# Mask and identity of the own tile as ready bf16 constants, with the first attention's order laid anew

## The chip, the cores and the metric

The kernel runs as one program on all eight cores of one Trainium2 chip, four on each of its two dies. Every core computes its own 128 tokens and exchanges nothing with the others. The metric is the device time of the slowest core in microseconds. TensorE multiplies and writes to PSUM, VectorE (DVE), ScalarE (ACT) and GpSimd (POOL) do the elementwise work, and the queue of SyncE (SP) issues the loads.

## The reference

Two post-norm layers over x of shape (2, 512, 256). Cut to what matters here, the first attention:

```python
    x = L0_attn_x                      # (2, 512, 256); 16 heads of 16
    q, k, v = (proj(Wq), proj(Wk), proj(Wv))
    scores = jnp.einsum('bhqd,bhkd->bhqk', q, k) * scale
    causal = jnp.tril(jnp.ones((T, T), dtype=bool))
    w = jnp.where(causal, jax.nn.relu(scores - ATTN_THRESHOLD), 0.0)   # threshold -0.1
    w = w / (jnp.sum(w, axis=-1, keepdims=True) + EPS)
    out = jnp.einsum('bhqk,bhkd->bhqd', w, v)
    x = _layernorm(x + out @ Wo.T)
    x = _layernorm(x + _L0_ffn_ref(x, ...))    # Hadamard transforms around a gated FFN, 1024 wide
    x = _layernorm(x + _L1_attn_ref(x, ...))   # 32 heads of 64, window 64, rotary, softmax
    x = _layernorm(x + _L1_ffn_ref(x, ...))    # gated FFN, 1024 wide
    return x
```

## The kernel before

Each core owns 128 tokens (`OWN`) and also computes the 64 before them (`HALO`), since the second attention looks back 64; together 192 (`NA`). The first attention of these 192 needs keys of up to 512 tokens, in four tiles of 128 (`kb` 0 to 3). Tile 2 holds the halo tokens and tile 3 the core's own tokens.

The heads come in two halves `m`. Eight score steps `scores0(m, kb)` each run products for four groups `g` of heads into four PSUM banks, and each bank is read by a `relu(m, kb, g)`, which adds 0.1 and clamps at zero into `weights0_t`: groups 0 and 2 on ScalarE (L818), 1 and 3 on VectorE (L993). `pv0(m, kb)` multiplies weights with v (L458). Causality is kept in two ways. For the halo in tile 2, GpSimd multiplies the finished weights with a triangle (`mask_halo(m)`, L1227), and `pv0(m, 2)` waits for it. For the own tile, TensorE first writes a product of an identity and a mask of 0 and -1e30 into each bank (L437) and adds the scores on it (L443). Both operands are bf16 and are made by VectorE from the `later` constants (`own_mask`, L970 and L971), which are loaded only once the first v product is done.

Before the scores, `qk0` makes q and k of both halves from two k-tiles of x each (L413), `q0` and `k0` copy them to SBUF on ScalarE or VectorE (L805, L976, L799, L982), and `v0` makes v. The `early` constants hold the factors of q0, the halo triangle and which tokens are valid. Ahead of everything, `warm` runs products of zeros (L397), before the first data have landed. ScalarE needs its function table loaded once ahead of its first function; the build puts that load there.

After the last `pv0`, the sums are copied (`out_sums`), turned (`turn0`, L473), divided, turned back (`at0`), multiplied with Wo (`wo0`), normed (`ln_stats`, `ln_rows`), turned again (`xt_first`, L513), given signs (L832 on ScalarE), transformed (`hada`) and fed to the first FFN (L588). Beside all this, the FFN's down weights are transformed: GpSimd sums and subtracts them in three rounds of four pieces (`tree_piece(n, piece)`, L1219), four TensorE products `prep_down` (L547) finish it, ScalarE gives signs (`sign_down`, L850) and GpSimd scales (`scale_down`).

The order of each engine in this part is written out as a table (`FRONT_TENSOR`, `FRONT_SCALAR`, `FRONT_VECTOR`, `FRONT_GPSIMD`), and so are the PSUM banks (`FRONT_BANKS`). An engine runs its list strictly in order. A step that takes a bank waits until its last readers are done.

## Time and profile before

| what | us |
|---|---|
| median of 2 runs (116.28 and 118.98) | 117.63 |
| the profiled execution | 116.15 |
| its span on the slowest core, core 7 | 114.4 |
| spans of the eight cores | 112.6 to 114.4 |
| busy on core 7: PE, DVE, ACT, POOL | 103.1, 68.1, 54.9, 55.1 |

The span runs from the first to the last instruction of a core. The profiled execution's time is 1.75 us longer than the longest span. All times in the rows are microseconds from the start of that core's span. PE stands for TensorE, and L413 is line 413 of the kernel. In the chain that ended last, each piece is a stretch in which that engine or transfer was what everything after waited for.

### The profile page before, as it was taken

What the parts mean: (1) busy time and instruction counts of PE and PEld (TensorE: products, weight loads), DVE (VectorE), ACT (ScalarE), POOL (GpSimd) and SP (SyncE); (2) the same over time, 40 slices, a digit from 0 to 9 for tenths busy, and PEclk for the clock granted to TensorE, in tenths of its full rate; (3) what the DMA queues carried; (4) which work ended last, traced back from release to release, by engine and by line L of the source; (5) the groups of instructions that cost most, each with busy time, mean ns of one, the idle gap of its engine ahead of it and who ended that gap; (6) DMA issues with size and microseconds to landing.
All of it is one profiled execution on the core that took longest, in us unless ns stands there. A gap on an engine that the chain in (4) does not pass through costs nothing.

```text
span 114.4 us, 2745 instructions; the slowest of 8 cores (112.6 to 114.4 us)
## 1 busy us (share of the span) xinstructions
PE 103.1 (90%) x993; PEld 74.7 (65%) x993; DVE 68.1 (60%) x216; ACT 54.9 (48%) x158; POOL 55.1 (48%) x68
## 2 busy tenths in 40 slices
PE   6897999689999789999999988999999999799950
PEld 2453664334644479999658677787777887599930
DVE  5004349654336389796546999999897510654331
ACT  0008445365582723222615273999998956022200
POOL 2000999983907889833124999985763000100010
PEclk9999999999999999999999999999999999999996
DMA  2998159999999999994000000000000000000001
GB/s 79 205 241 269 44 180 206 318 307 324 327 315 314 317 352 321 347 309 183 0 0 0 6 0 3 0 6 0 9 0 6 3 0 0 6 0 0 0 0 46
DMA packets 3037, 14.41 MB, mean 126 GB/s; under 512 B 464, under 2 KB 976, under 8 KB 2000
## 3 DMA queue, kind: packets, MB, share of 16 engines
q1 hardware_dynamic: 3024, 14.24, 40.5%
q8 instruction: 8, 0.13, 0.5%
q14 instruction: 5, 0.04, 0.1%
HBM read 14.11 MB, written 0.13 MB: 125 GB/s over the span
## 4 chain that ended last, share of the span: by engine, by line
PE 59%; issue 14%; DVE 12%; ACT 4%; DMA 4%; POOL 3%; POOLq 1%; SPq 0%; DVEq 0%; ACTq 0%
PE psum L588 9%; PE psum L716 6%; PE psum L443 5%; PE psum L677 4%; DMA x_t_and_w_qk<-in_first_k 4%; PE psum L700 4%; PE psum L426 3%; PE psum L547 3%; PE psum L686 3%; PE psum L413 3%; PE psum L560 2%; PE psum L458 2%; DVE weights_t L993 2%; PE psum L619 2%; DVE scores_bounded L1173 2%
## 5 line engine op out<-in xcount | busy, mean ns | idle before, releaser
L1219 POOL TENSOR_TENSOR down_tree<-down_tree 128x512 f32<-128x512 f32 x12 | 14.9, 1271 | 10.5 <-DMA down_tree<-in_down 10.5
L1232 POOL TENSOR_TENSOR ln_rstd<-ln_mean_var,minus_half 128x1 f32<-128x1 f32 x6 | 3.3, 552 | 29.7 <-DVE ln_mean_var L1016 16.0
L914 ACT ACTIVATE probs<-scores_bounded,minus_max 128x128 f32<-128x128 f32 x32 | 12.4, 393 | 0.0
L588 PE MATMUL psum<-x_t_hadamard,ug 128*128 128x192 f32 x64 | 11.5, 328 | 0.4 <-ACT x_t_hadamard L856 0.4
L818 ACT ACTIVATE weights_t<-psum,minus_threshold 128x384 f32<-128x384 f32 (+1 forms) x16 | 8.0, 550 | 8.0 <-PE psum L443 7.9
L993 DVE TENSOR_SCALAR weights_t<-psum 128x384 f32<-128x384 f32 (+1 forms) x16 | 7.6, 517 | 6.9 <-PE psum L443 6.7
L588 PEld LDWEIGHTS psum<-x_t_hadamard,ug 128*128 128x128 f32 x64 | 10.6, 190 | 1.0 <-ACT x_t_hadamard L856 0.7
L1173 DVE CUSTOM_DVE_ANT_0 scores_bounded<-psum,tables,rms_inverse_q 128x128 f32<-128x128 f32 x32 | 9.4, 346 | 1.2 <-PE psum L677 0.9
L1247 POOL TENSOR_TENSOR w_out<-w_out,w_out_mean 128x512 f32<-128x512 f32 x8 | 8.3, 1040 | 3.3 <-DVE w_out_mean L1084 2.9
L1268 POOL TENSOR_TENSOR rms_inverse_q<-sums_q,minus_half 128x4 f32<-128x4 f32 x8 | 8.2, 1028 | 3.1 <-DVE sums_q L1164 3.1
L574 PE MATMUL psum<-x_t_layer,ug 128*128 128x128 f32 x64 | 8.5, 279 | 0.8 <-DVE x_t_layer L1048 0.7
L619 PEld LDWEIGHTS psum<-x_t_layer,w_q 128*128 128x128 f32 x64 | 7.9, 191 | 1.7 <-issue 1.5
L574 PEld LDWEIGHTS psum<-x_t_layer,ug 128*128 128x128 f32 x64 | 8.1, 191 | 1.3 <-issue 0.9
L619 PE MATMUL psum<-x_t_layer,w_q 128*128 128x128 f32 x64 | 8.8, 281 | 0.0
L443 PE MATMUL psum<-q_t_by_parity,k_t 32*128 32x384 f32 (+1 forms) x64 | 7.0, 504 | 1.3 <-ACT k_t L799 0.7
L716 PE MATMUL psum<-w_out,out_t 128*128 128x256 f32 x32 | 7.9, 386 | 0.0
L866 ACT ACTIVATE silu_gate<-psum,later_constants 128x192 f32<-128x192 f32 x8 | 3.4, 421 | 9.5 <-PE psum L588 9.5
L413 PE MATMUL psum<-x_t_and_w_qk 128*128 128x192 f32 (+1 forms) x16 | 6.6, 564 | 0.3 <-DMA x_t_and_w_qk<-in_first_k 0.3
L677 PE MATMUL psum<-k_t,roped_q 32*64 32x128 f32 x256 | 5.6, 280 | 1.2 <-DVE sums_q L1164 0.7
L874 ACT ACTIVATE silu_gate<-gate_scaled 128x128 f32<-128x128 f32 x8 | 2.4, 307 | 8.1 <-DVE gate_scaled L1064 8.1
L1179 DVE TENSOR_TENSOR probs<-probs,prob_inverse 128x512 f32<-128x512 f32 x8 | 6.1, 756 | 0.3
L1241 POOL TENSOR_TENSOR down_folded<-down_folded,later_constants 128x512 f32<-128x512 f32 x4 | 4.3, 1089 | 3.9 <-ACT down_folded L850 3.8
(155 smaller groups left out, 213.6 us busy)
## 6 DMA issues: line engine op xcount, KB each, us to landing
ug<-in_ug SPq DMA_DIRECT2D x2, 1024.0 KB, 10.2
w_out<-in_wout SPq DMA_DIRECT2D x1, 2048.0 KB, 18.8
w_q<-in_w_q SPq DMA_DIRECT2D x2, 1024.0 KB, 25.4
ug<-in_ug SPq DMA_DIRECT2D x1, 2048.0 KB, 23.5
down_tree<-in_down SPq DMA_DIRECT2D x2, 512.0 KB, 8.5
w_kv<-in_w_kv SPq DMA_DIRECT2D x1, 1024.0 KB, 20.8
down<-in_down SPq DMA_DIRECT2D x1, 1024.0 KB, 29.2
x_t_and_w_qk<-in_first_k SPq DMA_DIRECT2D x2, 288.0 KB, 5.1
```

Source lines behind the costliest of these rows:

```text
L413: mm = nc.tensor.matmul(o, w[:, kb, m * P:(m + 1) * P], x, start=kb == 0, stop=kb == KB - 1)
L443: nc.tensor.matmul(o[:, 0:2 * n], k0t[r, m, kb * P:(kb + 1) * P], q0t[r, m, :, NA - n:NA], start=kb < TT - 1, stop=True, skip_group_check= ...
L574: mm = nc.tensor.matmul(o[:, 0:OWN], ug1[:, kb, n, u, :], x2[:, kb, HALO:NA], start=kb == 0, stop=kb == KB - 1)
L588: mm = nc.tensor.matmul(o[:, (1 - u) * NA:(2 - u) * NA], ug0[:, kb, n, u, :], hx[:, kb, :], start=kb == 0, stop=kb == KB - 1)
L619: mm = nc.tensor.matmul(o[:, z * OWN:(z + 1) * OWN], w_q1[:, u, kb, z, :], x2[:, kb, HALO:NA], start=kb == 0, stop=kb == KB - 1)
L677: mm = nc.tensor.matmul(o[qb * WIN:(qb + 1) * WIN, 0:P], qt[g, u, z, qb * WIN:(qb + 1) * WIN], kt[g, u // 4, z, qb * WIN:qb * WIN + P], st ...
L716: mm = nc.tensor.matmul(o[:, 0:C], a1[:, v % 2, b * n + g, :], wout[:, 2 * u + b, :], start=False, stop=u == NU - 1 and b == 1, skip_group ...
L914: e = nc.scalar.activation(pr[:, u % 3, r, :], sm[:, u % 3, r, :], ACT.Exp, bias=negm[:, u, r:r + 1], scale=-1.0, accum_out=psum1[:, u, r: ...
L993: nc.vector.tensor_scalar(wt[:, m, kb, g, :, NA - n:NA], o[:, 0:2 * n].rearrange("p (a q) -> p a q", a=2), -ATTN_THRESHOLD, 0.0, ALU.add, ...
L1173: nc.vector.tensor_tensor_reduce(sm[:, u % 3, r, :], o[:, 0:P], near, rq[:, u, r:r + 1], 3e38, ALU.add, ALU.min, negm[:, u, r:r + 1]).then ...
L1219: nc.gpsimd.tensor_tensor(o[:, :, z], a[:, :, 0], a[:, :, 1], ALU.subtract if z else ALU.add).then_inc(tree_done, 1)
L1247: nc.gpsimd.tensor_tensor(w, w, wout_mean[:, 2 * i:2 * i + 2].rearrange("p (b c) -> p b c", c=1).to_broadcast([P, 2, C]), ALU.subtract).th ...
```

## The change

The mask and the identity of the own tile are made on the host, as bf16, packed two to a float32 word, and come as 128 more columns of the `early` constants; the `later` ones lose the 128 columns of the triangle they were made from. VectorE's two steps and their semaphore are gone. `warm` runs nine products of zeros instead of six. The order tables and the bank tables are laid anew: head half 0 and key tile 0 come first, ScalarE starts with k's copy and not q's, GpSimd's second halo mask stands two tree pieces earlier, and the halo comes ahead of the own tile in the layer norm.

```diff
@@ FRONT_BANKS, RING
-    "q0": (4, 5),
-    "k0": (3, 2),
-    "v0": (3, 5),
+    "q0": (4, 2),
+    "k0": (5, 3),
+    "v0": (2, 5),
...
-    "xt_first": ((1,), (2, 5)),
+    "xt_first": ((5,), (4, 2)),
...
@@ FRONT_TENSOR
-    ("q0", 1, 0), ("q0", 0, 0), ("k0", 0, 0), ("k0", 1, 0), ("q0", 1, 1), ("q0", 0, 1), ("k0", 0, 1), ("k0", 1, 1),
+    ("q0", 0, 0), ("q0", 1, 0), ("k0", 0, 0), ("k0", 1, 0), ("q0", 0, 1), ("q0", 1, 1), ("k0", 0, 1), ("k0", 1, 1),
...
-    ("prep_down", 1), ("prep_down", 2), ("prep_down", 3), ("xt_first", 1, 1), ("xt_first", 1, 0), ("xt_first", 0, 0),
+    ("prep_down", 1), ("prep_down", 2), ("prep_down", 3), ("xt_first", 0, 0), ("xt_first", 1, 1), ("xt_first", 1, 0),
...
-WARM = (6, 3)
+WARM = (9, 3)
...
-        early = keep("early_constants", [TT + HALO + 2])
+        early = keep("early_constants", [TT + HALO + 2 + P])
...
-        later = keep("later_constants", [2 * P + KB + NI + 2 * NI + C + 2 * P])
+        later_keys, eye = (early[:, TT + HALO + 2 + h * HALO:TT + HALO + 2 + (h + 1) * HALO].bitcast(BF16) for h in range(2))
+        later = keep("later_constants", [2 * P + KB + NI + 2 * NI + C + P])
...
-            later_keys = place(s, "own_keys_masked", [P], BF16)
-            eye = place(s, "eye_bf16", [P], BF16)
...
-                    pe.wait_ge(mask0_set, 2)
+                    load_wait(pe, "early")
...
-            def own_mask():
-
-                load_wait(dve, "later")
-                nc.vector.tensor_copy(eye[:], ident).then_inc(mask0_set, 1)
-                nc.vector.tensor_scalar(later_keys[:], tri, -1.0, MASKED, ALU.add, ALU.mult).then_inc(mask0_set, 1)
-
...
+    own = np.concatenate([np.where(tri > 0, f(0), -f(MASKED)), np.eye(P, dtype=f)], axis=1).astype(f)
+
+    words = np.ascontiguousarray((own.view(np.uint32) >> 16).astype(np.uint16)).view(np.uint32).view(f)
+    early = np.concatenate([valid, tri_halo, parity, words], axis=1)
```

ScalarE's first instructions, before. What is named with "waits" is what must have happened first.

```order
L805 ACT_TABLE_LOAD [waits bank5_full]
L805 ACTIVATE q_t_by_parity<-psum,early_constants 128x192 [waits in_early]
L805 ACTIVATE q_t_by_parity<-psum,early_constants 128x192
L799 COPY k_t<-psum 128x512 [waits bank3_full]
L818 ACTIVATE weights_t<-psum,minus_threshold 128x384 [waits bank1_full,bias_set]
L818 ACTIVATE weights_t<-psum,minus_threshold 128x384 [waits bank4_full,bias_set]
```

The same after the change (its lines are numbered two lower here).

```order
L797 ACT_TABLE_LOAD
L797 COPY k_t<-psum 128x512 [waits bank5_full]
L803 ACTIVATE q_t_by_parity<-psum,early_constants 128x192 [waits bank2_full,in_early]
L803 ACTIVATE q_t_by_parity<-psum,early_constants 128x192
L816 ACTIVATE weights_t<-psum,minus_threshold 128x384 [waits bank1_full,bias_set]
L816 ACTIVATE weights_t<-psum,minus_threshold 128x384 [waits bank4_full,bias_set]
```

The k copy now stands ahead of the two of q, and the table load waits for no bank.

VectorE ahead of the own tile, before: the two steps that make the identity and the mask stand between two pairs of weight copies.

```order
L987 COPY v_and_ones<-psum 128x32x16 [waits bank5_full,v0_zeroed]
L993 TENSOR_SCALAR weights_t<-psum 128x384 [waits bank2_full]
L993 TENSOR_SCALAR weights_t<-psum 128x384 [waits bank0_full]
L970 CAST eye_bf<-later_constants 128x128 [waits in_later]
L971 TENSOR_SCALAR own_keys_masked<-later_constants 128x128
L993 TENSOR_SCALAR weights_t<-psum 128x384 [waits bank5_full]
L993 TENSOR_SCALAR weights_t<-psum 128x384 [waits bank2_full]
```

The same place after the change.

```order
L979 COPY v_and_ones<-psum 128x32x16 [waits bank5_full,v0_zeroed]
L985 TENSOR_SCALAR weights_t<-psum 128x384 [waits bank1_full]
L985 TENSOR_SCALAR weights_t<-psum 128x384 [waits bank4_full]
L985 TENSOR_SCALAR weights_t<-psum 128x384 [waits bank5_full]
L985 TENSOR_SCALAR weights_t<-psum 128x384 [waits bank1_full]
```

The cast and the mask are gone, and the weight copies follow one another.

ScalarE at the end of the weights, before: the sums of head half 0 (bank 6) were copied ahead of the last eight weight copies, of which the last four stand here.

```order
L823 COPY out_sums_t<-psum 128x384 [waits bank6_full]
L795 COPY psum<-x_rows 128x128 [waits bank6_emptied,in_x_rows]
L818 ACTIVATE weights_t<-psum,minus_threshold 128x384 [waits bank5_full,bias_set]
L818 ACTIVATE weights_t<-psum,minus_threshold 128x384 [waits bank3_full,bias_set]
L818 ACTIVATE weights_t<-psum,minus_threshold 128x2x128 [waits bank1_full,bias_set]
L818 ACTIVATE weights_t<-psum,minus_threshold 128x2x128 [waits bank5_full,bias_set]
L823 COPY out_sums_t<-psum 128x384 [waits bank7_full]
L795 COPY psum<-x_rows 128x256 [waits bank7_emptied,in_x_rows]
```

The same after the change.

```order
L816 ACTIVATE weights_t<-psum,minus_threshold 128x384 [waits bank5_full,bias_set]
L816 ACTIVATE weights_t<-psum,minus_threshold 128x384 [waits bank3_full,bias_set]
L816 ACTIVATE weights_t<-psum,minus_threshold 128x2x128 [waits bank0_full,bias_set]
L821 COPY out_sums_t<-psum 128x384 [waits bank6_full]
L816 ACTIVATE weights_t<-psum,minus_threshold 128x2x128 [waits bank5_full,bias_set]
L793 COPY psum<-x_rows 128x128 [waits bank6_emptied,in_x_rows]
L821 COPY out_sums_t<-psum 128x384 [waits bank7_full]
L777 ACT_TABLE_LOAD
```

The copy of half 0's sums now stands between the last two weight copies.

## Rows read from the trace of the kernel before

**Rows 1.** Lengths of the cores: span, mean granted TensorE clock.

```profile
core 1: 112.6 us, clock 0.993
...
core 7: 114.4 us, clock 0.992
```

**Rows 2.** Timeline of TensorE, core 1, then core 7: start, length, engine, line, tiles.

```profile
39.60 1.57 PE L588 MATMUL psum<-x_t_hadamard,ug 128*128 128x192 f32 x8 [0.42 <-ACT x_t_hadamard L856]
...
41.29 0.59 PE L588 MATMUL psum<-x_t_hadamard,ug 128*128 128x192 f32 x2 [0.42 <-ACT x_t_hadamard L856]
```

**Rows 3.** The chain that ended last, core 7: start, length, what.

```profile
8.46 1.28 ACT L805
...
9.75 0.73 ACT q_t_by_parity L805 x2
...
11.10 0.93 PE psum L443 x8
...
18.67 0.65 DVE eye_bf L970
19.33 1.23 DVE own_keys_masked L971
```

**Rows 4.** Timeline of TensorE, core 7, from its start.

```profile
0.99 2.74 PE L397 MATMUL psum<-zeros 128*128 128x512 bf16 x6 [0.99 <-DVE zeros L1200]
3.55 1.65 PE L413 MATMUL psum<-x_t_and_w_qk 128*128 128x192 f32 x4
5.51 4.91 PE L413 MATMUL psum<-x_t_and_w_qk 128*128 128x512 f32 x12 [0.30 <-DMA x_t_and_w_qk<-in_first_k]
```

**Rows 5.** Groups by form, 8.5 to 10 us, core 7: busy, mean ns.

```profile
L413 PE MATMUL psum<-x_t_and_w_qk 128*128 128x512 f32 x4 | 1.9, 592 | 0.0
```

**Rows 6.** Timeline of ScalarE, core 7, the k copy.

```profile
10.37 0.59 ACT L799 COPY k_t<-psum 128x512 f32<-128x512 f32 x1
```

**Rows 7.** Timeline of TensorE at the own tile, core 7, then core 1.

```profile
18.57 0.93 PE L443 MATMUL psum<-q_t_by_parity,k_t 32*128 32x384 f32 x8 [0.19 <-issue]
...
21.28 0.60 PE L437 MATMUL psum<-own_keys_masked,eye_bf 128*128 128x256 bf16 x4 [0.99 <-DVE weights_t L993]
...
17.82 0.93 PE L443 MATMUL psum<-q_t_by_parity,k_t 32*128 32x384 f32 x8 [0.19 <-issue]
...
19.59 0.60 PE L437 MATMUL psum<-own_keys_masked,eye_bf 128*128 128x256 bf16 x4
```

**Rows 8.** Timeline of VectorE, core 1: the mask of the own tile.

```profile
17.97 0.22 DVE L971 TENSOR_SCALAR own_keys_masked<-later_constants 128x128 bf16<-128x128 f32 x1
```

**Rows 9.** Timeline of GpSimd, core 7.

```profile
11.72 7.53 POOL L1219 TENSOR_TENSOR down_tree<-down_tree 128x512 f32<-128x512 f32 x6 [10.47 <-DMA down_tree<-in_down]
19.20 1.28 POOL L1227 TENSOR_TENSOR weights_t<-weights_t,early_constants 128x512 f32<-128x512 f32 x1
...
28.76 2.52 POOL L1219 TENSOR_TENSOR down_tree<-down_tree 128x512 f32<-128x512 f32 x2
```

**Rows 10.** Timeline of core 7, the last weight copies and weighted sums.

```profile
28.20 2.06 PE L458 MATMUL psum<-weights_t,v_and_ones 128*32 128x192 f32 x48
...
28.34 0.84 ACT L818 ACTIVATE weights_t<-psum,minus_threshold 128x256 f32<-128x256 f32 x2 [1.06 <-PE psum L443]
```

**Rows 11.** Timeline of core 7, down weights and the rows' transposes.

```profile
36.57 1.70 ACT L850 ACTIVATE down_folded<-psum,later_constants 128x256 f32<-128x256 f32 x4 [2.07 <-PE psum L547]
...
38.08 0.49 PE L513 MATMUL psum<-later_constants,x_rows 128*128 128x128 f32 x3
```

**Rows 12.** The page of core 7: GB/s moved in 40 equal slices of 2.86 us.

```profile
GB/s 79 205 241 269 44 180 206 318 307 324 327 315 314 317 352 321 347 309 183 0 0 0 6 0 3 0 6 0 9 0 6 3 0 0 6 0 0 0 0 46
```

**Rows 13.** Timeline of VectorE, core 2, its first work on the early constants.

```profile
9.45 0.22 DVE L963 COPY v_and_ones<-early_constants 128x64 f32<-128x64 f32 x1 [6.37 <-DMA early_constants<-in_early]
```

**Rows 14.** Busy time by engine, core 1, 4 to 5 us; clock, DMA share, GB/s last.

```profile
4.00:5.00 1.00, 0.89 (x3) 0.90 (x4) 0.00 (x0) 0.00 (x0) 0.00 (x0) 1.00 0.54 43
```

**Rows 15.** Timeline of TensorE, core 1, second half of k's products.

```profile
8.42 1.95 PE L413 MATMUL psum<-x_t_and_w_qk 128*128 128x512 f32 x4 [0.49 <-DMA x_t_and_w_qk<-in_first_k]
```

46 lines of the change are left out of this document (22 added, 24 removed), and 8 rows, old and new, of the table FRONT_TENSOR.

## Prediction

> **What bounds the kernel now.** I read the lengths of the cores first, then the chain that ended last, then the timeline of each engine where that chain turns. The slowest core, core 7, spans 114.4 us and the fastest, core 1, 112.6 us [rows 1]. The first product of the first feed-forward layer starts at 41.29 on core 7 and at 39.60 on core 1 [rows 2]. From there to the end both take the same: 114.4 - 41.29 = 73.1 and 112.6 - 39.60 = 73.0 us. So what tells cores apart lies before that product, in the first attention, and so does everything that the diff touches. The chain of core 7 shows two turns there away from TensorE [rows 3]. First, a table load of 1.28 us on ScalarE, then two q copies (0.73) and the k copy, before the first scores start at 11.10. Second, the bf16 identity and the mask on VectorE, 0.65 and 1.23 us in the chain, before the zero products of the own tile start at 21.28. Between those turns TensorE sets the pace.
>
> **The start of the scores.** Before, the automatic table load stands ahead of ScalarE's first function, the q copy, behind a wait for TensorE; in the new order it stands ahead of the k copy with no wait, so it runs while the inputs load. The k copy is now ScalarE's first work and half 0 of q VectorE's. Core 7: the last eight q and k products end at 5.51 + 4.91 = 10.42 [rows 4]. A 512-column product lasts 0.59 us [rows 5] and, in this stretch, follows the one before by 0.43 us (four of them busy for 1.9 us: (1.9 - 0.59) / 3 = 0.44). The k half that the first scores need is complete two products before the end, at 10.42 - 2 x 0.43 = 9.56. ScalarE copies it in 0.59, from 10.37 to 10.96 in the old order, and the scores follow 0.14 later [rows 3, 6]. New: 9.56 + 0.03 to start + 0.59 + 0.14 = 10.32, a gain of 0.78 us. It can't be much more, as TensorE is free of the last k product only at 10.42 - 0.59 + 0.43 = 10.26. ScalarE's second job, the other half of q (0.73), ends near 10.9; the v products, which take its bank, come behind the scores (0.93 busy), at 11.2 or later, so it hides.
>
> **Nine zero products.** Six start at 0.99 and the first real product at 3.55 [rows 4]. They come (3.55 - 0.99) / 6 = 0.43 us apart, the pace of 1.2 GHz for 512 columns; the profile's granted clock has no entry so early, so I read the level from durations. Three more end at 3.55 + 3 x 0.43 = 4.83. They were idle filling only until the q data came: the four q products are pushed from 3.55 to 4.83. On core 7 TensorE reaches the 2.4 GHz level at about 6.7: the last twelve products fill 4.91 us at 5.51 [rows 4], where at the high level four of 192 columns (0.16 apart) and eight of 512 (0.43 apart) would fill 4.3, and one and a half of 512 at double length explain the rest. There the four q products (0.32 apart at the low level, twice 0.16) now end at about 6.1, after which the k products start, 0.6 us later than 5.51. Part of this is won back, since more of the k products now fall behind the rise: the first has run two thirds by 6.7 and ends at 6.84, three more end at 8.13, the next four q products (0.16 apart) at 8.78, against 8.53 before. Cost 0.25 us, on the path, because k's second half is no longer waiting for data there. On a core whose clock rises before 5 it costs nothing, as k's first half lands at 5 to 6 us anyway. Bounds: 0 to 0.45. A gain, the clock rising sooner, is a rival below. Net for this part: 10.57 against 11.10, -0.53 us.
>
> **The own tile.** On core 7, scores start at 18.57 and the own tile's zero products at 21.28: 2.71 us [rows 7]. On core 1 the same two are at 17.82 and 19.59: 1.77 us. The orders are the same; what differs is VectorE. Core 1 makes the mask in 0.22 us [rows 8]; core 7 has 1.23 us of the same row in its chain [rows 3], about the length of one piece on GpSimd (7.53 / 6 = 1.26, [rows 9]): it waits out a GpSimd instruction. The Trainium skill ("SBUF — State Buffer", "Who interferes with whom") states that a VectorE copy in its two-port mode and a GpSimd instruction lock a port pair against each other for a whole instruction; by this rule, the trace agrees. With both steps gone, 1.77 is left everywhere, which is scores, their copy to SBUF and the bank's release. Core 7 gains 0.94, core 1 nothing, so the gain is at most what the cores are apart. What is late next is that same release: the new bank table again makes each step wait for the first two copies of the step before it, so no step gets shorter than 1.77 to 1.9.
>
> **GpSimd.** Seven pieces instead of six stand ahead of the first halo mask: they come (19.20 - 11.72) / 6 = 1.25 apart, so the mask starts at 11.72 + 7 x 1.25 = 20.5 and ends at 21.8 [rows 9]. The weighted sum that wants it stands behind the first scores by 7.47 (to the scores ahead of the own tile), 1.77 (to the own tile), about 2 (to the next scores) and 0.9 (those): at 10.57 + 12.1 = 22.7 on core 7, so 0.9 us of cover. The second mask now has three pieces behind it and not two, and comes two steps sooner in TensorE's order; before, the tree ended at 28.76 + 2.52 = 31.28, just ahead of the product that reads it. Now 12 pieces and two masks, 12 x 1.25 + 2 x 1.28 + 11.72, end near 29.3 with no wait; the product comes at 31.3 less the 1.5 gained, 29.8. I count 0: in the chain before, TensorE's own work leads up to that product. If the cover were gone, each microsecond of delay of the tree would be one on the path.
>
> **What the new order costs later.** In ScalarE's order the copy of head half 0's sums (384 columns; some 0.5 us by the 0.59 for k's 512) now stands between the last two copies of weights, which ended at 28.34 + 0.84 = 29.18 [rows 10]. The last then ends at 29.6 instead; the last sixteen of the 48 products want it, and they begin at about 29.6 (28.20 + two thirds of 2.06). With a release of 0.1 to 0.3 behind it, that is 0 to 0.5 of delay; I take 0.2. Then the transposes of the normed rows: three products 0.11 apart from 38.08, and ScalarE's one was second; it is third now, and its bank 4 is that of the third down product, which ScalarE leaves at 36.57 + 1.70 = 38.27 [rows 11]. So +0.11 at least and 0.4 at most; I take 0.2, on the path, since ScalarE's sign step was already last there. The layer norm in the other order costs nothing: its rows are wanted at 38.08, behind 2.8 us of down products.
>
> **The constants.** The early load grows from 70 to 198 columns of 128 rows, 35 to 99 KB, the later one shrinks by 64. On core 2 VectorE starts on it at 9.45 [rows 13], with q's copy right behind. At the 241 to 269 GB/s of the slices before 11.4 us [rows 12], 64 KB are 0.25 us. Then core 2's q copy (no longer than k's 0.59) ends at 9.70 + 0.59 = 10.3, and its scores start at 10.45 at the earliest, still sooner than core 7's 10.57. Count 0, bounds 0 to the 1.5 us below. The Trainium skill ("DMA: Bandwidth & Descriptors", "Specifications") says that pieces under 512 B miss line rate; the load's rows grow from 280 to 792 B, so by this rule even the 0.25 would shrink, and the sum stays.
>
> **Sum.** -0.53 - 0.94 + 0.2 + 0.2 = -1.07 us on core 7. The other cores lie 0.2 to 1.8 us under it now and, with the same 1.77 and scores no later than 10.5, end at 113.1 or less, so core 7 stays last at 113.3. The profiled execution took 116.15 us, 1.75 more than its span: 116.15 - 1.07 = **115.1 us**. The median of the two runs shown is 117.63 (116.28 and 118.98); the lower one agrees with the profile, and I forecast against these two.
>
> **Rivals.** (1) *The zero products do what they may be for*: on core 7 the clock rises before the k products, as unbroken work precedes it. Against it: work was unbroken there from 0.99 to 5.2 but for 0.3 us, and the level still rose only at 6.7. Then the 0.25 comes back, and if the two late costs also hide, 0.4 more: 114.5 to 114.9. Chance 0.16. (2) *The gain is taken back*: the mask's wait is replaced by another wait for banks, or the two late costs are at their upper ends (0.9 together). Sum -0.6 to 0, so 115.6 to 116.1. For it: every step already waits on copies. Chance 0.14. (3) *Slower*: the longer early load holds back the loads beside and behind it, k's second half and the tree. At the lowest rate that a stretch of these shows, 43 GB/s on core 1 [rows 14], 64 KB cost 1.5 us. Landing of k's second half sets the scores on core 1 (TensorE waits 0.49 us for it, [rows 15]), which would end at 112.6 + 1.5 + 0.4 = 114.5, and the tree would start 1.5 later and hold the halo-masked sums by up to 0.6 more. It decides from a delay of about 1.4 us: 116.3 to 116.9. Against it: the stretch of 43 GB/s is one microsecond long, and at the usual rate the delay is 0.25. Chance 0.08. (4) *More than I can account for*: all cores gain the whole 0.78 and 0.94 and more: under 113.8. Chance 0.05, and 0.57 for my forecast (114.6 to 115.6).
>
> **The numbers.** Forecast, (1) and (2) together hold 0.87 and span 114.5 to 116.1; with the spread of single runs on both sides I give 114.1 to 116.7. Two per cent of 116.2 is 2.3 us, which is about what a measurement of this kernel can tell from no change. Only (4), and a run of the old kernel near its upper time, pass it on the fast side: faster 0.10. Slower by over 2% would be 118.5, (3) at more than its bound: 0.04. Within: 0.86.
>
> **What would show it.** The table load near 1 us and not at 8.46; first scores at 10.3 to 10.6; nine zero products to 4.83 and the k products of core 7 at 6.1; scores to own tile 1.77 us on every core; tree done near 29.3; the last weights copy at 29.6 relative to the old clock and the sign step 0.1 to 0.3 later behind the transposes; 73.0 us from the first feed-forward product to the end. I am wrong if the scores don't start sooner, if the step before the own tile stays above 2 us, or if the last 73 us change.

## The result, and the profile after

The changed kernel takes 116.09 us in the median (115.24 to 118.73, 41 runs), the kernel before, run beside it, 116.62 (115.94 to 120.19, 40 runs). The ratio is 0.9953, 95% interval 0.9938 to 0.9968: faster by about 0.55 us, where I had forecast 1.07 us, and the median lies above the 114.6 to 115.6 us that I gave my forecast. Some executions of either kernel come out some 2 us or more longer; the ratios, here and below, leave these out.

The two profiled executions show none of this gain: 116.18 against 116.15 us, and a longest span of 114.4 us in both. What follows reads from them where the time of the single stages went.

On core 7, on which the forecast was worked out, nearly everything came as written. The timeline of TensorE, core 7 of the changed kernel (start, length, engine, line, tiles), from its start to the scores of the own tile:

```profile
0.99 4.02 PE L395 MATMUL psum<-zeros 128*128 128x512 bf16 x9 [0.99 <-DVE zeros L1192]
4.80 5.89 PE L411 MATMUL psum<-x_t_and_w_qk 128*128 128x192 f32 x16
10.62 0.93 PE L441 MATMUL psum<-q_t_by_parity,k_t 32*128 32x384 f32 x8
...
18.13 0.93 PE L441 MATMUL psum<-q_t_by_parity,k_t 32*128 32x384 f32 x8 [0.22 <-issue]
18.98 0.86 PE L456 MATMUL psum<-weights_t,v_and_ones 128*32 128x192 f32 x16
19.90 0.60 PE L435 MATMUL psum<-early_constants 128*128 128x256 bf16 x4
20.43 0.71 PE L441 MATMUL psum<-q_t_by_parity,k_t 32*128 32x256 f32 x8
```

and ScalarE's on the same core:

```profile
0.74 1.28 ACT L797 ACT_TABLE_LOAD   x1 [0.74 <-PEq L1384]
9.87 0.58 ACT L797 COPY k_t<-psum 128x512 f32<-128x512 f32 x1 [7.85 <-PE psum L411]
10.35 0.74 ACT L803 ACTIVATE q_t_by_parity<-psum,early_constants 128x192 f32<-128x192 f32 x2
```

The table load stands at 0.74 and not at 8.46 [rows 3]. The first scores start at 10.62 instead of 11.10: 0.48 sooner, forecast 0.53. From the scores ahead of it to the own tile's zero products there are 19.90 - 18.13 = 1.77 us, as on every other core, against 2.71 [rows 7]. The late part of the same core, TensorE first, then ScalarE:

```profile
26.88 2.27 PE L456 MATMUL psum<-weights_t,v_and_ones 128*32 128x192 f32 x48
29.08 1.33 PE L471 MATMUL psum<-later_constants,out_sums_t 128*128 128x128 f32 x8
...
36.71 0.63 PE L511 MATMUL psum<-later_constants,x_rows 128*128 128x128 f32 x3
38.21 0.56 PE L535 MATMUL psum<-x_t_signed,later_constants 128*128 128x192 f32 x2 [0.87 <-ACT x_t_signed L830]
...
40.17 1.57 PE L586 MATMUL psum<-x_t_hadamard,ug 128*128 128x192 f32 x8 [0.42 <-ACT x_t_hadamard L854]
```

```profile
27.40 0.47 ACT L821 COPY out_sums_t<-psum 128x384 f32<-128x384 f32 x1
27.76 0.49 ACT L816 ACTIVATE weights_t<-psum,minus_threshold 128x256 f32<-128x256 f32 x1
...
37.74 0.37 ACT L830 ACTIVATE x_t_signed<-psum,later_constants 128x128 f32<-128x128 f32 x1 [0.85 <-PE psum L511]
```

The copy of the sums stands ahead of the last weights copy, and the 48 weighted sums take 2.27 instead of 2.06 us [rows 10]. The transposes are followed by the Hadamard products after 1.50 us, against 1.25 before. The first feed-forward product starts at 40.17 against 41.29 [rows 2]: 1.12 us sooner, and the rest is 73 us as before.

But core 7 is not the last core any more. The lengths of the cores, changed kernel:

```profile
core 0: 112.6 us, clock 0.996
...
core 2: 114.4 us, clock 1.000
core 3: 113.2 us, clock 0.996
core 4: 113.5 us, clock 0.994
...
core 6: 113.7 us, clock 0.998
core 7: 113.1 us, clock 0.994
```

Core 2 now spans the 114.4 us that core 7 had. Its chain begins with a transfer, and VectorE's first work shows why (chain, then VectorE's timeline, core 2):

```profile
2.58 7.74 DMA early_constants<-in_early
11.15 0.93 PE psum L441 x8
```

```profile
10.34 0.56 DVE L968 TENSOR_TENSOR q_t_by_parity<-psum,early_constants 128x384 f32<-128x384 f32 x1 [7.26 <-DMA early_constants<-in_early]
```

In [rows 13] this core had the constants at 9.45. And further on TensorE stands still, in the middle of a group of equal products that nothing holds (core 2, TensorE):

```profile
27.41 0.52 PE L456 MATMUL psum<-weights_t,v_and_ones 128*32 128x192 f32 x4
28.51 1.93 PE L456 MATMUL psum<-weights_t,v_and_ones 128*32 128x192 f32 x44 [0.58 <-issue]
30.37 1.09 PE L471 MATMUL psum<-later_constants,out_sums_t 128*128 128x128 f32 x6
```

"Issue" means that no semaphore is what it waited for. The starts of the products on both sides of the pause lie 0.91 us apart; cores 4, 5 and 6 have the same pause at the same product, 0.63 us long. What comes 1.3 to 1.4 us ahead of its end is a packet of instructions. The DMA view of core 2 between 26.0 and 27.2 us, changed kernel (queue, kind: packets, MB, busy share):

```profile
q1 hardware_dynamic: 40, 0.36, 100.4%
q8 instruction: 1, 0.02, 5.0%
```

This packet of 16 KB runs from 26.14 to 27.10 there. On the eight cores it starts at 24.4 to 26.1 us, in the kernel before at 22.3 to 24.2; there TensorE came to that part of its program later and had no pause.

So two things were missing in my sum, both on cores that I had not worked out: a late start on core 2, and a pause for instructions on cores 2, 4, 5 and 6. The experiments are about their size.

There is a third, and it needs no experiment. Which core is last is not a property of the core. In 36 executions of the changed kernel every one of the eight is last at least once, core 0 in 8 of them, core 2 in 6 and core 7 in 3; the kernel before behaves alike. So the worst core of one profile is partly a draw, and the mean of the eight says more on what an edit is worth. The stages of both profiled executions, mean of the eight cores, in us:

| stage | before | changed |
|---|---|---|
| start of the core to the first scores | 10.74 | 10.56 |
| to the scores ahead of the own tile | 7.47 | 7.50 |
| to the own tile's zero products | 2.45 | 1.77 |
| own tile's scores to the product that turns the sums | 8.37 | 8.93 |
| to the transposes of the normed rows | 7.90 | 7.63 |
| to the first feed-forward product | 3.20 | 3.45 |
| to the end | 73.05 | 73.00 |

The zero products themselves take 0.53 us in both. The mean span falls from 113.71 to 113.38, by 0.33 us.

### The profile page after: what moved, and what is told of

It is laid out like the page before. It is cut to its first block, busy times and chain, and to the rows that moved or that the text cites. A ratio compares the mean times of both kernels' runs of the same rounds, so it can differ in the third digit from the quotient of the medians.

```text
span 114.4 us, 2749 instructions; the slowest of 8 cores (112.6 to 114.4 us)
## 1 busy us (share of the span) xinstructions
PE 103.6 (91%) x996; PEld 75.2 (66%) x996; DVE 66.1 (58%) x214; ACT 54.6 (48%) x158; POOL 55.0 (48%) x68
## 4 chain that ended last, share of the span: by engine, by line
PE 67%; issue 14%; DMA 7%; DVE 6%; ACT 2%; SPq 1%; POOLq 1%; POOL 0%; DVEq 0%; ACTq 0%
PE psum L586 9%; DMA early_constants<-in_early 7%; PE psum L714 6%; PE psum L441 6%; PE psum L617 5%; PE psum L456 5%; PE psum L675 4%; PE psum L698 4%; PE psum L424 3%; PE psum L545 3%; PE psum L684 3%; PE psum L558 2%; DVE scores_bounded L1165 2%; PE psum L603 2%; PE psum L628 2%
## 5 line engine op out<-in xcount | busy, mean ns | idle before, releaser
L1211 POOL TENSOR_TENSOR down_tree<-down_tree 128x512 f32<-128x512 f32 x12 | 15.0, 1271 | 11.6 <-DMA down_tree<-in_down 11.4
L586 PEld LDWEIGHTS psum<-x_t_hadamard,ug 128*128 128x128 f32 x64 | 10.6, 190 | 1.0 <-ACT x_t_hadamard L854 0.7
L441 PE MATMUL psum<-q_t_by_parity,k_t 32*128 32x384 f32 (+1 forms) x64 | 7.0, 504 | 0.8 <-issue 0.5
L456 PE MATMUL psum<-weights_t,v_and_ones 128*32 128x192 f32 (+1 forms) x128 | 6.5, 317 | 0.6 <-issue 0.6
L456 PEld LDWEIGHTS psum<-weights_t,v_and_ones 128*32 128x32 f32 x128 | 3.8, 109 | 4.1 <-issue 3.8
## 6 DMA issues: line engine op xcount, KB each, us to landing
ug<-in_ug SPq DMA_DIRECT2D x2, 1024.0 KB, 11.1
```

The source lines that it names most:

```text
L441: nc.tensor.matmul(o[:, 0:2 * n], k0t[r, m, kb * P:(kb + 1) * P], q0t[r, m, :, NA - n:NA], start=kb < TT - 1, stop=True, skip_group_check= ...
L456: mm = nc.tensor.matmul(o[32 * h4:32 * h4 + 32, i * NA + a0:(i + 1) * NA], vaug[:, kb, 2 * HG * m + HG * i + h4, :], wt[:, m, kb, 2 * i + ...
L586: mm = nc.tensor.matmul(o[:, (1 - u) * NA:(2 - u) * NA], ug0[:, kb, n, u, :], hx[:, kb, :], start=kb == 0, stop=kb == KB - 1)
L1211: nc.gpsimd.tensor_tensor(o[:, :, z], a[:, :, 0], a[:, :, 1], ALU.subtract if z else ALU.add).then_inc(tree_done, 1)
```

## The experiments

All ratios are to the kernel before, run beside it on the same chip; the experiments ran on four different chips. Behind most of them stand 8 to 12 executions, but only six behind e8, e11, e13 and e16, five behind e10 and two behind e15. "S" is the start of the first scores. In the expectations, "own tile's successor" or "scores that follow the own tile" means the score products (L441) right behind the own tile's zero products (L435), 20.43 in the timeline above; the "scaling of the sums" is the first product that turns them (L471). I call the distance between the two W. The loads held by SyncE wait for the next scores, those of half 1, tile 2, at 22 us. "Fetch" is the start of the 16 KB instruction packet, counted from S. All from one profile of each kernel, eight cores.

| kernel | ratio (95% interval) | S mean, last | W, range | fetch after S |
|---|---|---|---|---|
| before | 1 | 10.74, 11.10 | 8.36 to 8.38 | 11.9 to 13.6 |
| changed | 0.9953 (0.9938 to 0.9968) | 10.56, 11.15 | 8.65 to 9.42 | 13.9 to 15.0 |
| e1, six zeros | 0.9944 (0.9909 to 0.9978) | 10.37, 11.84 | 8.65 to 8.95 | 13.7 to 14.9 |
| e2, mask in later constants | 0.9947 (0.9917 to 0.9977) | 10.19, 10.64 | 8.65 to 9.42 | 13.7 to 14.8 |
| e3, late order as before | 0.9940 (0.9909 to 0.9970) | 10.34, 10.71 | 8.33 to 9.42 | 14.0 to 14.9 |
| e4, all weights held | 0.9937 (0.9910 to 0.9965) | 10.29, 10.72 | 8.66 to 8.68 | 10.5 to 10.6 |
| e5, mask alone on before | 0.9958 (0.9920 to 0.9995) | 10.67, 11.15 | 8.36 to 8.84 | 11.4 to 12.9 |
| e6, k first alone on before | 1.0000 (0.9977 to 1.0023) | 11.10, 12.53 | 8.36 to 8.41 | 12.5 to 13.5 |
| e7, e2 + e3 + w_out held, six zeros | 0.9939 (0.9913 to 0.9964) | 10.29, 11.02 | 8.33 to 9.23 | 14.0 to 15.1 |
| e8, the same, nine zeros | 0.9899 (0.9865 to 0.9933) | 10.55, 11.13 | 8.33 to 9.14 | 13.9 to 14.6 |
| e9, w_out and later ones held | 0.9955 (0.9925 to 0.9985) | 10.39, 10.69 | 8.65 to 9.70 | 13.5 to 15.2 |
| e10, e2 + e3 + hold behind 1 MB | 0.9847 (0.9823 to 0.9870) | 10.46, 10.97 | 8.33 to 8.34 | 10.5 to 12.3 |
| e11, twelve zeros | 0.9928 (0.9910 to 0.9947) | 10.78, 11.34 | 8.58 to 8.59 | 12.3 to 13.8 |
| e12, e2 + e3 + all held | 0.9967 (0.9947 to 0.9986) | 10.47, 10.83 | 8.33 to 8.36 | 10.5 to 11.1 |
| e13, hold behind 1 MB | 0.9914 (0.9886 to 0.9942) | 10.69, 11.46 | 8.65 to 8.66 | 11.1 to 12.7 |
| e14, the same hold on before | 0.9983 (0.9961 to 1.0005) | 10.74, 11.09 | 8.36 to 8.38 | 11.0 to 12.8 |
| e15, ten zeros | 0.9892 (0.9866 to 0.9918) | 10.57, 10.91 | 8.57 to 8.59 | 11.4 to 13.8 |
| e16, eight zeros | 0.9985 (0.9948 to 1.0022) | 10.58, 11.27 | 8.65 to 9.14 | 13.7 to 14.7 |

**Zero products: e1.**

```diff
-WARM = (9, 3)
+WARM = (6, 3)
```

> The changed kernel with six zero products instead of nine. By my sum the three more cost 0.25 us on a core whose clock rises near 6.5 us and nothing on one whose clock rises before 5, so the four q products start at 3.55 instead of 4.83 and the first scores come 0.1 to 0.3 us sooner: 0.2 us faster than the changed kernel, 0.993 to 0.994 of the kernel before (the changed one is at 0.9953). Rival: the nine make the clock rise sooner on some cores; then without them the first scores come no sooner or later, 0.995 to 0.998. Theory of the early load: on core 2 nothing changes, its scores still wait for VectorE's q copy behind the early constants. Theory of the instruction refill: the stall of 0.6 to 0.9 us in the last weighted sums stays where it is or grows by what the front gains, which would leave the time at 0.995.

No difference that the interval can tell. Without core 0, S is 10.16 on the mean, earlier than the changed kernel's 10.56 as by my sum. But core 0 starts its scores at 11.84 and is the last core, 114.4 us. The first entry of its granted clock comes at 9.3 us, on the other cores of e1 at 3.9 to 5.8, and its products show that it ran at the low level till then; against the 4.91 us of [rows 4] the twelve last ones take (core 0, TensorE):

```profile
3.84 1.65 PE L411 MATMUL psum<-x_t_and_w_qk 128*128 128x192 f32 x4
5.94 5.96 PE L411 MATMUL psum<-x_t_and_w_qk 128*128 128x512 f32 x12 [0.45 <-DMA x_t_and_w_qk<-in_first_k]
```

The pause stays on four cores. Core 4 shows where it lies, first the changed kernel, then e1:

```profile
26.70 0.52 PE L456 MATMUL psum<-weights_t,v_and_ones 128*32 128x192 f32 x4
27.53 1.93 PE L456 MATMUL psum<-weights_t,v_and_ones 128*32 128x192 f32 x44 [0.30 <-issue]
```

```profile
26.88 0.53 PE L456 MATMUL psum<-weights_t,v_and_ones 128*32 128x192 f32 x7
27.71 1.74 PE L456 MATMUL psum<-weights_t,v_and_ones 128*32 128x192 f32 x41 [0.30 <-issue]
```

Three zero products fewer ahead, and the pause comes three products later, after seven instead of four. With eight zero products (e16, below) it comes after five (core 4):

```profile
26.77 0.52 PE L456 MATMUL psum<-weights_t,v_and_ones 128*32 128x192 f32 x5
27.60 1.93 PE L456 MATMUL psum<-weights_t,v_and_ones 128*32 128x192 f32 x43 [0.31 <-issue]
```

So it stands at a fixed count of instructions, not at an operation that waits for data. I read it as the edge of a fetched block.

**The size of the early load: e2.** The 128 columns of words go to the later constants:

```diff
-        early = keep("early_constants", [TT + HALO + 2 + P])
+        early = keep("early_constants", [TT + HALO + 2])
-                    load_wait(pe, "early")
+                    load_wait(pe, "later")
```

> The changed kernel with the ready bf16 mask and identity in the later constants, so that the early load is 70 columns again (35 KB instead of 99). Theory of the early load: its landing goes back from about 6.9 to about 6.2 us after the issue on the mean of the cores, the tree starts sooner by as much, core 2's scores start at 10.7 instead of 11.15 and the others 0.1 sooner or the same: 0.2 to 0.4 us faster than the changed kernel, 0.992 to 0.9935 of the kernel before, with core 2 no longer last. Rival, my sum on record: the load is paid with 0.25 us beside the path, so 0.995 stays. Theory of the refill: the stall in the last weighted sums stays, as the bulk loads are the same.

The load did what the theory says: from issue to landing 6.0 us on the mean, against 6.9 in the changed kernel. The time did not follow: 0.9947 can't be told from the changed kernel's 0.9953. Over all kernels with the new order, those with the small load have S at 10.42 on the mean (e2, e8, e10, e12, 32 cores), those with the large one and nine zeros at 10.46 (changed, e3, e4, e9, e13, 40 cores). The large load sets the start on single cores only: TensorE waits 0.25 and 0.80 us for VectorE's q copy, the first reader of that load, on cores 2 and 6 of the changed kernel (11.15 and 10.74), and 0.54 and 0.25 us on cores 2 and 3 of e13 (11.46 and 10.57). As an explanation of the missing half microsecond on the mean it falls.

**The late order: e3.**

```diff
-    ... ("relu", 1, 1, 2), ("relu", 1, 3, 0), ("out_sums", 0),
-    ("relu", 1, 3, 2), ("seed_first", 0), ("out_sums", 1), ...
+    ... ("relu", 1, 1, 2), ("out_sums", 0), ("seed_first", 0), ("relu", 1, 3, 0),
+    ("relu", 1, 3, 2), ("out_sums", 1), ...
-    "xt_first": ((5,), (4, 2)),
+    "xt_first": ((1,), (2, 5)),
```

> The changed kernel with the two late pieces of order put back: ScalarE copies head half 0's sums ahead of the last two copies of weights, and the transposes of the normed rows have their old order and banks. By my sum these two took 0.2 us each, and the trace of the changed kernel shows 0.2 and 0.25: so 0.3 to 0.45 us faster, 0.9915 to 0.993 of the kernel before. On core 7 the last three weighted sums to the scale of the sums take 2.0 instead of 2.2 us, and the transposes 1.25 instead of 1.49. Rival: the copy of the sums in its old place waits for the sums and holds the last weights copies, so 0.2 is lost where 0.2 is won, 0.993 to 0.995. On the cores where the refill of TensorE's instructions stalls it in the last weighted sums, the 0.2 hides in that stall and only the 0.25 shows.

On core 3 W falls to 8.33, against 8.65 on the cores of the changed kernel that do not pause: the whole cost of the copy. On three it is 8.6 to 8.9 and on four 9.1 to 9.4, as much as in the changed kernel: the pause has eaten it, since its end is set by the packet and not by what TensorE did before. The transposes take 1.36 us instead of 1.49; before it was 1.25, so order and banks are half of that cost only, and where the other half comes from is open. The ratio, 0.994, can't be told from the changed kernel's.

**The pause itself: e4.** The weights are the bulk of the traffic. Now they wait:

```diff
+            filled(sp, ("scores0", 1, 2, 3))
             load(ug0[:, 0], "ug0_0", dram["ug0"][0])
```

> The changed kernel with the loads of the first feed-forward weights held on SyncE until the scores of step 3 are filled, so that fewer bytes stand in the DMA queues when TensorE's next 16 KB of instructions are fetched. Theory of the refill: in the changed kernel this fetch starts at 24.4 to 26.1 us (before at 22.3 to 24.2) and TensorE stands for 0.6 to 0.9 us on cores 2, 4, 5 and 6 about 1.3 us behind its end; held loads bring the fetch back to 23 to 24 and the stall to nothing: 0.3 to 0.6 us faster if no load comes too late, 0.990 to 0.993 of the kernel before. Rival: the stall has another cause (it stays though the fetch moves), 0.995. Rival on the slow side: the feed-forward weights land after TensorE wants them at about 40 us, and the first products wait: 1.0 or more.

The mechanism shows here. The fetch starts 10.5 to 10.6 us after S on every core, with nothing else in the DMA view; so it was asked for then or sooner. The program of TensorE is the same in the changed kernel, so its 13.9 to 15.0 mean at least 3.4 us of standing behind other bytes. The DMA view of core 2 between 21.1 and 22.5 us, with this packet and no other:

```profile
DMA packets 1, 0.02 MB, mean 12 GB/s; under 512 B 0, under 2 KB 0, under 8 KB 0
...
q8 instruction: 1, 0.02, 5.5%
```

W is 8.66 to 8.68 on all eight cores. The ratio moved only to 0.9937, and the chain of the last core says why (core 5, 114.4 us):

```profile
23.81 17.83 DMA w_out<-in_wout
41.66 0.70 DVE w_out_mean L1076
```

w_out comes too late for VectorE's work on it, and the tail of that core, from the first feed-forward product to the end, is 74.25 us instead of 73.0 (73.27 on the mean of the eight): the slow rival was right about a late weight, though it was another one.

**A smaller hold: e9, and with the other edits e8 and e7.** Only w_out and what follows it waits; e8 adds the edits of e2 and e3, e7 also six zeros.

```diff
+            filled(sp, ("scores0", 1, 2, 3))
             load(wout[:], "wout", dram["wout"])
```

> The changed kernel with SyncE holding the loads from w_out on (not the first feed-forward weights) until the scores of the own tile's successor are filled. Refill theory: the two loads of 1 MB issued at about 12 us are moved by some 20 us, the fetch of TensorE's instructions then meets short queues and lies at 21 to 23 us, so no core stands in the last weighted sums: own tile's scores to the scaling of the sums take 8.66 us on all eight. In the run that held everything, w_out landed at 41.66 on core 5 and its tail was 1.25 us longer; here it has the 2 MB in front already out of the way, lands 4 to 6 us sooner, and the tail is 73.0 everywhere. 0.9925 to 0.9945 of the kernel before. Rival: the first feed-forward loads alone delay the fetch enough to leave the stall: 0.995 to 0.997.

> The changed kernel with the mask and identity in the later constants, the late order as before, and the loads from w_out on held; nine zero products stay. By the sums of the stages: first scores at 10.2 on the mean of the cores, 7.5 to the own tile as in the changed kernel, 2.3 for it, 8.33 instead of 8.66 to 9.42 us to the scaling of the sums (no stall, no late copy), 7.62 and 1.36 to the second half of the transposes, then 74.9: 112.3 on the mean core and 112.8 on the last: 0.988 to 0.991 of the kernel before, the fastest kernel so far. Rival: the held loads or the copy of the sums cost elsewhere, 0.993.

> As the run with the same three edits and nine zero products, but with six. If the three more zero products only cost, its first scores start 0.1 to 0.2 us sooner and it is 0.001 to 0.002 faster: 0.987 to 0.990. Theory that the nine guard against a late rise of the clock: in the run of the changed kernel with six, one core in eight reached the 2.4 GHz level only at 9.3 us and started its scores at 11.84, and the slowest core sets the time; in the 32 cores profiled with nine the latest rise was at 7.0. Then single executions of this kernel are spread wider to the slow side by up to 1.5 us, and its median is the same as with nine, or above it.

In e9 the rival was right: with 2 MB ahead of it the fetch stays at 13.5 to 15.2, W goes up to 9.70 on core 4, and nothing is gained. e8 is 0.9899 as expected, but not for all the reasons: S was 10.55, not 10.2, core 3 still has W = 9.14, and four more cores have 8.59 to 8.60, 0.27 above the 8.33 of the rest. e7 comes out at 0.9939; the executions that its ratio counts lie between 114.98 and 116.19 us, those of e8 between 115.08 and 115.82. In the profiles the first entry of the granted clock came later than 7.1 us on 2 of the 48 cores with six zeros (both at 9.3, and both the last of their kernel) and on none of 96 with eight to twelve. That fits a guard against a late rise, but two cores are few, and the intervals of e7 and e8 overlap: whether the three zeros are worth their cost is not shown.

**The best version: e10.** The hold goes between the two halves of the first feed-forward weights; e12 holds both.

```diff
             load(ug0[:, 0], "ug0_0", dram["ug0"][0])
+            filled(sp, ("scores0", 1, 2, 3))
             load(ug0[:, 1], "ug0_1", dram["ug0"][1])
```

> The kernel with the two other edits and nine zero products (ratio 0.990 there), but with the hold moved: one load of the first feed-forward weights (1 MB) goes ahead, the second and all behind it wait for the scores that follow the own tile. Refill theory: 1 MB at some 310 GB/s is through at about 20 us, the fetch of instructions at 20.8 us meets empty queues as in the run that held everything (there at 20.4 to 21.2), own tile's successor to the scaling of the sums takes 8.33 us on all cores, the w_out load lands 3 us sooner than there and delays no tail. Mean core 112.1, last core 112.6 if the first scores are at 10.3 on the mean: 0.984 to 0.989. Rival: the fetch still waits behind the megabyte, and it stays at 0.990.

> As the run with one megabyte ahead, but all loads from the first feed-forward weights on wait. The fetch lies at 20.4 to 21.2, no stall, 8.33 us from the own tile's successor to the scaling of the sums. Whether it is better than with 1 MB ahead hangs on w_out alone: here it lands at 37 to 41.7 us and VectorE's means of it have to be done before the second feed-forward layer; one core in eight had its tail 1.25 us longer in the earlier run. 0.985 to 0.990, and 0.002 above the kernel with 1 MB ahead where such a core is the last.

e10 is 0.9847, 114.82 us against 116.50: faster than both kernels, by 1.7 us and some 1.2. W is 8.33 to 8.34 on all eight cores (core 1, TensorE):

```profile
27.23 1.94 PE L456 MATMUL psum<-weights_t,v_and_ones 128*32 128x192 f32 x48
29.10 1.34 PE L471 MATMUL psum<-later_constants,out_sums_t 128*128 128x128 f32 x8
```

48 products in 1.94 us, against 2.27 in the changed kernel, where the copy of the sums is still in the way. e12 has the same W and is at 0.9967: its tails are 73.0 to 74.3 us, 73.51 on the mean against 72.96 in e10. Another 0.18 us lie between the turned sums and the transposes. I had put 0.002 between the two; it is 0.012. Against e8, e10 is 0.0052 faster, 0.6 us; the stages show 0.24 us of it in W (8.33 instead of 8.57 on the mean), and for the rest both have few executions behind them. The chain of core 4 of e12:

```profile
23.44 17.48 DMA w_out<-in_wout
40.95 0.70 DVE w_out_mean L1076
```

**One edit each, with its control: e13 and e14.** The hold of e10 on the changed kernel, and on the kernel before.

> The changed kernel with one edit: of the first feed-forward weights one load of 1 MB goes ahead, all behind it wait for the scores that follow the own tile. Refill theory: TensorE's 16 KB of instructions are fetched at 20.8 to 23.3 instead of 24.4 to 26.1, no core stands in the last weighted sums, and own tile's successor to the scaling of the sums takes 8.66 us on all eight (8.65 to 9.42 in the changed kernel). The last core then is some 0.6 us shorter: 0.989 to 0.991 of the kernel before, against 0.9953. Rival: what the two held kernels differed by (0.9899 and 0.9847) came from another gain than the stall, a faster w_out or less traffic beside the first attention, and the changed kernel gains nothing that its stages show: 0.994 to 0.996.

> The kernel before with the same hold. It has no stall in the last weighted sums (8.36 to 8.38 us on all cores), so by the refill theory the hold gives nothing: 0.998 to 1.001. By the rival, in which less traffic helps by itself, it gains 0.4 to 0.5% here as well: 0.995.

e13: no core pauses, W is 8.65 to 8.66, and the ratio goes from 0.9953 to 0.9914, 0.45 us. It does so although core 2 starts its scores at 11.46 in the profile. There, on core 2, the 48 products run through:

```profile
27.86 2.27 PE L456 MATMUL psum<-weights_t,v_and_ones 128*32 128x192 f32 x48
```

e14, where there is no pause to remove: 0.9983, not told from 1. (In the old order the step that SyncE waits for comes later, so the loads are held some 3 us longer than in e13.) That the hold removes the pause is shown. What the pause alone is worth in the kernel's time is not: 0.0039 less e14's 0.0017 is 0.0022, and the intervals of the three ratios allow for 0.004 either way. The profile's own price agrees with it, though: 0.28 us on the mean core of the changed kernel, or 0.0024.

**Parts alone on the kernel before: e5 and e6.**

```diff
-    ("own_mask",), 
-                    pe.wait_ge(mask0_set, 2)
+                    load_wait(pe, "later")
```

> The kernel before with one part of the change alone: the bf16 mask and identity come ready (in the later constants), VectorE makes neither. ScalarE still has its table load in the path of the first scores. The copy of k first alone gave a ratio of 1.0: its gain in front was waited out at VectorE's mask. Here the first scores start as before (10.35 to 11.10, mean 10.7), the own tile's scores follow by 1.77 on every core, its successor starts at 20.1 to 20.9, and the last core gains what the mask cost it, 0.9 to 1.4 us less whatever takes its place. Theory of the refill: this front reaches TensorE's next block of instructions 0.3 to 0.4 us later than the changed kernel, so the stall is on fewer cores or shorter, but not gone if the fetch is as late as there (24.4 us or more). 0.993 to 0.996. Rival: the mask step was no loss of its own, and the cores wait for the tree on GpSimd instead: 0.998 to 1.0.

```diff
-    ("q0", 1), ("k0", 0), 
+    ("k0", 0), ("q0", 1), 
```

> The kernel before with one edit of the change: ScalarE copies k's first half ahead of its half of q, which frees the table load; six zero products, small early load, old order elsewhere. By my working the first scores come 0.78 us sooner on a core like core 7, and by my six-zero experiment, whose first scores start at 9.8 to 10.6 on seven cores against 10.35 to 11.10 in the kernel before, about 0.5 us sooner on the mean; the mask step on VectorE is still there and is what tells the cores apart (scores to own tile 1.8 to 3.3 us). Refill theory: TensorE reaches the last weighted sums only 0.5 us sooner, the refill that ended at 23.5 to 25.8 us is still in time, no stall. So 0.3 to 0.6 us faster than before, 0.995 to 0.997. Rival: what is won in front is waited out again at the mask, since GpSimd and its tree don't move with the scores: 0.998 to 1.0.

e5: the own tile follows the scores by 1.77 us on all cores, S is as before, and 0.9958 is about all that the whole change gives, in an interval that reaches to 0.9995. Its fetch comes early (11.4 to 12.9), and no core pauses; one has W = 8.84 since it waits 0.5 us for GpSimd's halo mask. e6 gives nothing at all, but not for my reason. S is no sooner on its eight cores (10.28 to 12.53). In the old tables the first scores are written to banks 1, 0, 4 and 5, and bank 5 is the one that ScalarE's half of q has to leave; that copy now stands behind the one of k (core 2, ScalarE, then TensorE):

```profile
9.74 0.58 ACT L799 COPY k_t<-psum 128x512 f32<-128x512 f32 x1 [7.72 <-PE psum L413]
10.22 0.74 ACT L805 ACTIVATE q_t_by_parity<-psum,early_constants 128x192 f32<-128x192 f32 x2
```

```profile
11.05 0.93 PE L443 MATMUL psum<-q_t_by_parity,k_t 32*128 32x384 f32 x8 [0.50 <-ACT q_t_by_parity L805]
```

In the new tables the first scores take banks 1, 0, 4 and 5 as well, but ScalarE's half of q is in bank 2. So the k copy in front pays only together with the new bank tables, and this run says nothing on whether a gain in front survives the mask.

**Why the fetch is late: e11, e15, e16.** Only `WARM` differs: 12, 10, 8.

> The changed kernel with twelve zero products instead of nine. They end at about 6.1 us at the low level of the clock, 1.28 later than the nine, and k's first half lands at 5 to 6. If zeros only cost, the first scores move from 10.4 on the mean to 10.8 or more, and the time goes up by 0.4 us: 0.998 to 1.0. If they guard against a late rise of the clock and nine do so already, the same. If more zeros bring the rise forward on all cores, the scores stay at 10.4: 0.995.

> The changed kernel with ten zero products. In kernels with the new order and six or nine the fetch of instructions starts 13.7 to 15.0 us after the first scores, with the old order, or with twelve zeros, 12.0 to 13.8 us. Theory of the place: the fetch is asked for when TensorE's sequencer comes to a fixed count of instructions; a few more zeros put that count ahead of a wait instead of behind it, and the fetch is 1.3 to 1.9 us earlier. Then ten zeros give either the late value or the early one on all eight cores alike, never a mix. Rival: it hangs on the traffic of the moment, and the cores are spread over both.

> The changed kernel with eight zero products. By the theory of the place it lies between two late ones (six and nine), so its fetch starts 13.7 to 15.0 us after the first scores on all cores, and some of them stand 0.6 to 0.9 us in the last weighted sums. Rival, the traffic of the moment: a mix of early and late fetches.

With six, eight and nine zeros the 24 cores fetch 13.7 to 15.0 us after S, and some pause in each kernel; with ten and twelve the 16 fetch after 11.4 to 13.8 (12.6 and 13.1 on the mean, against 14.5 with nine) and none pauses (core 3 of e15):

```profile
27.18 2.26 PE L456 MATMUL psum<-weights_t,v_and_ones 128*32 128x192 f32 x48
```

The ranges touch, so the traffic spreads the fetch by a microsecond or more; but it also hangs on where the request falls in TensorE's program: with one more product ahead it comes 1.8 us sooner on the mean. e15 is 0.9892, and against the 0.9953 with nine zeros that would be 0.7 us for one product of zeros; with two executions behind it I take the direction from it and not the size. e16 is 0.9985, its pause on two cores; its interval takes in the changed kernel's. e11 pays for its zeros (S 10.78) and is still at 0.9928. That the request moved from behind a wait of TensorE to ahead of it is my reading of the jump; no view shows the request. With ten and twelve zeros there is also something new: the step ahead of the own tile's takes 2.08 instead of 1.94 us on all cores, put down to a VectorE copy. Its cause was not looked for.

## Why the prediction was wrong

The edits did what I had written, and the sum came out for the core that it was made for: -1.12 us on core 7 where I had -1.07. That this is so close is in part luck, since a gain that I had not foreseen (0.27) covers late costs larger than written (0.53 for 0.4) and a smaller gain in front. What failed is the step from core 7 to the kernel's time.

By its number the result lies just inside what I had given to rival 2 (115.6 to 116.1). But its conditions did not come about: no other wait for a bank took the mask's place, and the two late costs stayed at 0.53, below the 0.9 of their upper ends.

**The start of the scores, nine zero products** (-0.53): -0.48 on core 7. The table load and the k copy came as written, nine zeros to 4.80. But over three kernels with the old front (before, e5, e14) S is 10.72 on the mean, over five with the new one 10.46: a gain of 0.26, half of what I had counted. In the kernel before, TensorE stood 0.52 to 0.69 us for ScalarE's k copy on six of the eight cores and not at all on cores 1 and 3, 0.46 on the mean; core 7 was one of the three with most to win:

```profile
11.10 0.93 PE L443 MATMUL psum<-q_t_by_parity,k_t 32*128 32x384 f32 x8 [0.69 <-ACT k_t L799]
```

And its start is no fixed number: in e14, which is the kernel before up to that point, the same core starts its scores at 10.34, and core 4 at 11.09 instead of 10.64. The zeros cost less than the 0.25 of my sum on the mean: S is 10.33 with six of them in the new order (e1 and e7) and 10.42 to 10.46 with nine.

**The own tile** (-0.94): right for core 7, 1.77 us on every core in every kernel without VectorE's steps, and it is the part that pays. e5 shows it alone: 0.9958. But what it saves is 0 to 1.49 us, by core (most on core 3), and 0.68 on the mean. So 0.26 us of the miss lie here, between core 7 and the mean.

**GpSimd** (0): right in effect. On core 7 the first halo mask ended at 22.49 and the product that wants it came at 22.85, the tree ended at 30.0, just ahead of its product at 30.25.

```profile
12.52 8.74 POOL L1211 TENSOR_TENSOR down_tree<-down_tree 128x512 f32<-128x512 f32 x7 [11.27 <-DMA down_tree<-in_down]
21.21 1.28 POOL L1219 TENSOR_TENSOR weights_t<-weights_t,early_constants 128x512 f32<-128x512 f32 x1
...
26.14 3.86 POOL L1211 TENSOR_TENSOR down_tree<-down_tree 128x512 f32<-128x512 f32 x3
```

The tree began 0.8 later than in [rows 9], so the cover of 0.9 that I had counted was 0.4. The second halo mask stands one tree piece earlier than before and not two, behind nine pieces instead of ten.

**What the new order costs later** (+0.4): +0.28 for the copy of the sums (W from 8.37 to 8.65) and +0.25 for the transposes; between them a gain of 0.27 that I had not foreseen (from the turned sums to the transposes 7.63 us instead of 7.90), whose cause is open.

**The constants** (0): mis-sized. I took 0.25 us for 64 KB; the landing was 0.6 later on the mean of eight cores in this profile (6.9 us after the issue, before 6.3), and on core 2 VectorE began on it at 10.34 instead of the 9.70 of my working. Larger pieces, 792 bytes instead of 280, did not make the load as cheap as I had argued. So "its scores start at 10.45 at the earliest" became 11.15, which is the kind of delay of rival 3, on a core that it did not name. By the runs this matters on single cores, not on the mean.

**Sum**: the step that failed is "the other cores end at 113.1 or less, so core 7 stays last". It takes one execution's last core for the last core, and all others as free of new waits. In the changed kernel's profile the others end at 112.6 to 114.4, three of them above 113.4. Two things stand in place of that step. First, the gain on core 7 is not the gain on the mean core, which in these two profiles is -0.18 and -0.68 in front, then +0.28, -0.27 and +0.25: without the pause -0.6 us and not -1.07. Second, TensorE's pause for instructions had no term and no rival: 0.49 us of W on cores 4, 5 and 6, 0.76 on core 2, 0.28 on the mean. Taken out alone, by the hold, it gives 0.45 us in the ratios (e13), of which up to the 0.2 of e14 may be the hold's own. By the profiles the mean core gained 0.33 us where I had 1.07; the pause is somewhat over a third of what was missing, and the larger part is that core 7 had more to win than the mean. One profile of each kernel stands behind this split, and the executions' own gain is 0.55, so its shares are rough.

## What to carry to other kernels

A sum made on the slowest core prices a change for that core; when the cores lie within 2 us of each other, the same sum must be made for the next ones before the last one is named, and when the last core changes from one execution to the next, the mean of the cores is the better thing to price. When TensorE reaches a place sooner, look what else has to be there by then, its instructions too: find the instruction packets in the DMA view, see how long ahead of their use they land, and keep large loads that aren't needed yet out of the queues at that time. A pause inside a run of equal products, on several cores at the same product and with no releaser, is the sign, and an instruction more or less ahead of it is a cheap test.

## What the runs showed of the hardware

Instructions come in packets of 16 KB on a queue of their own, q8, and are moved by the DMA engines that move the loads. That q8 is TensorE's I infer from the pauses: 29 of them in eight kernels, each ending 0.8 to 1.6 us after the end of such a packet (on core 2 above at 28.51 after 27.10), and after 7, 5 or 4 products with 6, 8 or 9 zeros ahead. With idle queues the packet started 10.5 us after S; with six to nine zeros, the new order and 2 MB or more ahead it started at 13.5 to 15.2. The pause cost 0.2 to 1.0 us of W. With ten or twelve zero products at the start instead of nine the packet came 1.4 to 1.8 us sooner after S on the mean, some 18 us behind those zeros.

The page of core 2 of the changed kernel has all of it in one line, and I had passed over the like of it in the kernel before:

```profile
q8 instruction: 8, 0.13, 0.5%
```
